# Scale and shift, squares and f16 rounding on VectorE and GpSimd in the iterations beside the head

### What does this kernel compute?

```python
h = layer_norm(x @ fc0_w + fc0_b, ln0_g, ln0_b)
for i in range(4):
    h = layer_norm(spectral_conv(h, w1[i], w2[i]) + conv(h, conv_w[i]) + conv_b[i], ln_g[i], ln_b[i])
    if i < 3:
        h = gelu(h)
# the head
h = gelu(h @ fc1_w + fc1_b)
h = gelu(h @ fc2_w + fc2_b)
h = (h @ fc3_w + fc3_b)[..., 0]
# then a class token, window attention, 8 experts top 2, linear attention, 8 experts top 1
```

### Which lines change?

In iterations 17 to 19 gain and shift are applied by VectorE (`last_state`, one tensor_scalar in place), the squares of slots 18 and 19 are computed by VectorE (`late_square`, one tensor_tensor), and the rounding to f16 by GpSimd (a copy ahead of its subtraction in `low_h`). The semaphores are the same; one wait of the convolution at (19, 0) now asks for one deviation more.

```diff
--- before.py
+++ after.py
@@ -305,6 +305,7 @@
     STACK_AT = {2: (0, 3), 4: (1, 0), 5: (1, 1), 7: (1, 2)}
 
     PAIRS = NCH * WQ // 2
+    HEAD_FROM = FORWARD + 1
 
 
     CONV_STEPS, LATE_STEPS = 5, 7
@@ -502,7 +503,7 @@
                 pe.wait_ge(s["x_split"], g + 1)
             if 8 * g + t >= 2:
 
-                pe.wait_ge(s["dev_ready"], 8 * g + t - (1 if t == 0 or g <= FORWARD + 1 else 0))
+                pe.wait_ge(s["dev_ready"], 8 * g + t - (1 if g <= FORWARD + 1 or (g, t) == (FORWARD + 2, 0) else 0))
             if P == 0:
                 product(conv_bank(g, t)[:],
                         lambda e: fc0_w[:, (e * NCH + t) * 128:(e * NCH + t + 1) * 128],
@@ -817,13 +818,13 @@
             for t in range(NCH):
                 for f in first_takes(g, t):
                     half_high(g + 2, f)
-                if g >= 0:
+                if 0 <= g < HEAD_FROM:
                     gelu(g, t)
                 if t in TAKE_Y_AT and has_forward(g - 1):
                     spec_y_high(g - 1, TAKE_Y_AT[t][0])
-                if g >= 0:
+                if 0 <= g < HEAD_FROM:
                     high_h(g, t)
-                if following:
+                if following and g < HEAD_FROM:
                     square(g + 1, t)
                 if has_forward(g - 2) and not has_last_modes(g - 2) and t == 2:
                     take_mix(g - 2, 0)
@@ -890,6 +891,26 @@
             d = dev_chunk(g, t)
             dve.tensor_tensor(d, d, scale[n % SCALES][:], ALU.mult).then_inc(s["normed"], 1)
 
+        def last_state(g, t):
+
+            dve.wait_ge(s["normed"], 8 * g + t + 1)
+            if (g, t) == (HEAD_FROM, 0):
+
+                dve.wait_ge(s["gelu_done"], 8 * g)
+            chunk = dev_chunk(g, t)
+            dve.tensor_scalar(chunk, chunk, gain[:, LAYERS:LAYERS + 1], shift[:, LAYERS:LAYERS + 1],
+                              ALU.mult, ALU.add).then_inc(s["gelu_done"], 1)
+
+        def late_square(g, t):
+
+            dve.wait_ge(s["dev_ready"], 8 * g + t + 1)
+            if (g, t) == (HEAD_FROM + 1, 0):
+
+                dve.wait_ge(s["square_ready"], 8 * g)
+            dve.wait_ge(s["var_added"], 8 * g + t + 1 - SQ)
+            dve.tensor_tensor(squares[:, (t % SQ) * CHUNK:(t % SQ + 1) * CHUNK], dev_chunk(g, t), dev_chunk(g, t),
+                              ALU.mult).then_inc(s["square_ready"], 1)
+
         def spec_y_low(g, f):
             dve.wait_ge(s["fy_high"], A_FILLS * g + f + 1)
             dve.tensor_tensor(spec_y_view(1, f), turn_ps[f % 2][:, 0:8 * 2 * SK].rearrange(
@@ -1016,8 +1037,12 @@
                     normalize(g, t)
                 if following:
                     deviation(g + 1, t)
+                if g >= HEAD_FROM:
+                    last_state(g, t)
                 if t % HALF_NCH == 0:
                     root_ops(g, t, range(2))
+                if following and g >= HEAD_FROM:
+                    late_square(g + 1, t)
                 if t in TAKE_Y_AT and has_forward(g - 1):
                     spec_y_low(g - 1, TAKE_Y_AT[t][0])
                 if has_forward(g - 2) and not has_last_modes(g - 2) and t == 2:
@@ -1101,8 +1126,11 @@
                                    ).then_inc(s["centered"], 1)
 
         def low_h(g, t):
+            state = hidden[g % nq]
+            if g >= HEAD_FROM:
+                pool.wait_ge(s["gelu_done"], 8 * g + t + 1)
+                pool.tensor_copy(state[:, t * CHUNK:(t + 1) * CHUNK], dev_chunk(g, t)).then_inc(s["h_high"], 1)
             pool.wait_ge(s["h_high"], 8 * g + t + 1)
-            state = hidden[g % nq]
             pool.tensor_tensor(state[:, QCOLS + t * CHUNK:QCOLS + (t + 1) * CHUNK],
                                dev_chunk(g, t),
                                state[:, t * CHUNK:(t + 1) * CHUNK], ALU.subtract
```

### Where does the old version spend its time?

One profiled execution on the slowest core, in us unless ns is written; L12 is line 12 of the kernel. 1 busy time (PEld: TensorE's weight loads), 2 busy tenths in 40 slices (PEclk: granted clock), 3 DMA queues, 4 the chain that ended last, 5 costly groups with the idle time before them and its releaser, 6 DMA issues.

```text
span 1163.7 us, 31066 instructions; the slowest of 8 cores (1153.4 to 1163.7 us)
## 1 busy us (share of the span) xinstructions
PE 903.9 (78%) x12953; PEld 588.8 (51%) x12953; DVE 578.4 (50%) x1083; ACT 634.5 (55%) x1118; POOL 495.6 (43%) x737
## 2 busy tenths in 40 slices
PE   5339988797879887988899879898793783966847
PEld 2115667676667665766677653332121352545723
DVE  4255556764576555666565542323103567356357
ACT  1246657664665666655666569598890521532230
POOL 3884458843587545676534342223200610420010
PEclk9999589997999999899999889798996555555557
DMA  6277796978796878777877745344412000000000
GB/s 160 61 144 132 172 178 132 164 132 175 162 150 113 162 163 155 164 141 122 149 139 139 140 108 138 93 113 112 118 30 70 1 1 1 1 1 1 1 0 10
DMA packets 216320, 120.67 MB, mean 104 GB/s; under 512 B 183586, under 2 KB 184914, under 8 KB 216180
## 3 DMA queue, kind: packets, MB, share of 16 engines
q1 hardware_dynamic: 216180, 118.68, 50.2%
HBM read 61.60 MB, written 10.89 MB: 62 GB/s over the span
## 4 chain that ended last, share of the span: by engine, by line
PE 42%; ACT 19%; DVE 14%; issue 11%; DMA 7%; POOL 4%; SPq 3%; ACTq 0%; DVEq 0%; POOLq 0%
PE bank L203 17%; ACT dev L739 5%; DVE dev L891 4%; ACT rows L798 3%; DMA rows<-hidden 3%; PE bank L1321 3%; PE bank L629 3%; ACT squares L728 3%; DVE half_inv L873 2%; PE bank L493 2%; PE bank L591 2%; PE bank L616 2%; POOL hidden L1106 1%; DMA scale<-rstd_dram 1%; PE bank L644 1%
## 5 line engine op out<-in xcount | busy, mean ns | idle before, releaser
L1106 POOL TENSOR_TENSOR hidden<-dev,hidden 128x512 f16<-128x512 f32 x160 | 188.8, 1180 | 339.6 <-ACT hidden L745 339.6
L739 ACT ACTIVATE dev<-dev,shift,gain 128x512 f32<-128x512 f32 x160 | 130.8, 817 | 175.8 <-DVE dev L891 175.0
L883 DVE TENSOR_SCALAR dev<-bank,bias 128x512 f32<-128x512 f32 x160 | 119.6, 748 | 196.6 <-PE bank L203 196.0
L891 DVE TENSOR_TENSOR dev<-dev,scale 128x512 f32<-128x512 f32 x160 | 131.0, 819 | 93.2 <-DMA scale<-rstd_dram 92.5
L728 ACT ACTIVATE squares<-dev 128x512 f32<-128x512 f32 x160 | 99.6, 622 | 59.8 <-DVE dev L883 59.5
L203 PE MATMUL bank<-fwd_y,rows 128*128 128x52 f16 x1536 | 104.8, 229 | 15.3 <-DMA rows<-hidden 12.6
L493 PE MATMUL bank<-squares,mean_sel 128*32 128x64 f32 x2560 | 78.1, 246 | 49.3 <-ACT squares L728 46.0
L203 PE MATMUL bank<-hidden,conv_w 128*128 128x512 f16 x384 | 115.4, 412 | 0.0
L203 PE MATMUL bank<-inv_y,half_inv 104*128 104x256 f16 x768 | 114.9, 290 | 0.0
L203 PEld LDWEIGHTS bank<-inv_y,half_inv 104*128 104x128 f16 x768 | 97.7, 147 | 33.1 <-issue 9.1
L203 PEld LDWEIGHTS bank<-fwd_y,rows 128*128 128x128 f16 x1536 | 99.5, 168 | 20.5 <-DMA rows<-hidden 11.1
(11 more groups left out here) (264 smaller groups left out, 1562.4 us busy)
## 6 DMA issues: line engine op xcount, KB each, us to landing
scale<-rstd_dram SPq DMA_DIRECT2D x160, 256.0 KB, 4.1
mix_w<-in_mix_w SPq DMA_DIRECT2D x16, 624.0 KB, 6.3
mix_w<-hidden SPq DMA_DIRECT2D x132, 64.0 KB, 2.0
rstd_dram<-rstd SPq DMA_DIRECT2D x160, 32.0 KB
spec_dram<-stage SPq DMA_DIRECT2D x32, 156.0 KB, 3.3
mixed<-spec_dram SPq DMA_DIRECT2D x16, 312.0 KB, 3.4
variants<-hidden SPq DMA_DIRECT2D x60, 64.0 KB, 2.0
rows<-hidden SPq DMA_TRANSPOSE x128
```

The costliest lines, as they stand in the source:

```text
L739: act.activation(chunk, chunk, ACT.Gelu if 1 <= P < LAYERS else ACT.Identity, bias=shift[:, P:P + 1], scale=gain[:, P:P + 1]).then_inc(s[" ...
L883: dve.tensor_scalar(dev_chunk(g, t), conv_bank(g, t)[:], 1 / W_SCALE, bias[:, P:P + 1], ALU.mult, ALU.add).then_inc(s["dev_ready"], 1)
L891: dve.tensor_tensor(d, d, scale[n % SCALES][:], ALU.mult).then_inc(s["normed"], 1)
L1106: pool.tensor_tensor(state[:, QCOLS + t * CHUNK:QCOLS + (t + 1) * CHUNK], dev_chunk(g, t), state[:, t * CHUNK:(t + 1) * CHUNK], ALU.subtra ...
```

### How long did it take before?

| | |
|---|---|
| time, median of 3 (range) | 1161.81 us (1160.83 to 1166.8) |
| the profiled execution: its time / span | 1165.47 us / 1163.7 us |
| spans of the 8 cores | 1153.4 to 1163.7 us |
| granted clock of the cores | 0.796 to 0.833 |
| busy, share of the span: TensorE / ScalarE / VectorE / GpSimd | 78% / 55% / 50% / 43% |
| iterations 17 to 19 beside the head | about 693 to 842 us |
| the last head alone | about 842 to 872 us |

### What was predicted before the run?

The prediction took ScalarE and TensorE as both nearly full beside the head, with TensorE setting the pace after the change. Gains of 4 us in iteration 19 and 5.5 in 17 and 18, about 9.5, gave 1152.5 us, range 1146 to 1160.

### Faster or slower?

Run time went down by 0.59%.

| | before | changed |
|---|---|---|
| median of 15 runs (range) | 1162.38 us (1157.45 to 1179.95) | 1157.26 us (1150.17 to 1167.92) |
| ratio to before, 95% interval | | 0.9941 [0.9916, 0.9966] |
| the profiled execution: span of the slowest core | 1163.7 us | 1154.4 us |
| median span of the cores of each die | 1158.9 / 1159.5 us | 1149.2 / 1149.3 us |
| busy: TensorE / ScalarE / VectorE / GpSimd | 78 / 55 / 50 / 43% | 78 / 51 / 53 / 45% |

The ratio is a gain of 6.9 us of 1162.4, with an interval from 3.9 to 9.8. It leaves out the slow runs, in which the cores of one die take longer at a lower granted clock, and so is not the ratio of the two medians.

A forecast was written before the change was run, and what follows sets the result against it.

The forecast's parts named there:

- The main cause: Beside the head, 693 to 842 us: 45 us of scale-and-shifts, roundings and squares leave nearly full ScalarE for idle VectorE and GpSimd.
- The last of the three iterations: Iteration 19, 808 to 842 us: nearly the head's work alone, 34 us against the last head's 30, so 4 us go.
- The first two iterations: Iterations 17 and 18: TensorE's 44 us of work against 48 and 52 us taken, counted as 2.5 to 3 us gained each.
- the waits at the head's turn and the spells at the granted clock of 0.5 stay: Iterations 17 and 18: these waits and slow-clock spells remain, so the gain is counted as only 2.5 to 3 us each.
- The 44 us of TensorE's work: Iterations 17 and 18: 16 head pairs at 1.8 us, 28.8, plus eight chunks of 1.31 + 0.59 us, 15.2.
- That TensorE sets the pace once ScalarE is relieved: Iterations 17 to 19: the moved work fits into VectorE's and GpSimd's idle time, and TensorE then sets the pace.
- The costs on the new engines: VectorE gets 40 operations of about 0.75 and 0.8 us, 31 us; GpSimd 24 roundings of at most 1.2 us, 29 us.
- The sum: Over iterations 17 to 19: 4 + 5.5, about 9.5 us gained.
- The way to the other side: VectorE's state and square delay the next deviation; with slow scale loads TensorE keeps clock 0.5 longer: 1169 us; slower 0.06.

### Why was the prediction right in sign and range, and where its terms missed?

**The main cause holds.** The prediction said that the kernel gains because 45 us of work leave ScalarE, which was nearly full beside the head, for engines with room. With the changed kernel and ScalarE given spare jobs of the same kinds and durations (826, 630 and 632 ns), whose results nobody uses, the ratio to before was 1.0018 [0.9996, 1.0041], against 0.9941 [0.9916, 0.9966] for the change. So ScalarE's freed time is the gain, and the earlier or cheaper results of VectorE and GpSimd are none of it that the interval would show.

**The last of the three iterations, forecast 4 us, gave 5.7.** Here TensorE convolves nothing, so there is room for the head to run faster: the stretch between the ends of two heads went from 42.6 to 36.9 us (means of 8 cores in one profiled execution of each kernel, here and below). With only this iteration moved it went to 36.3, and the whole stage, from the first deviation of the tower's slot 18 to the end of the last head, from 184.3 to 177.5 us. The forecast took the last head, which runs alone, as the pace to come, 30 us for 119 matmuls. That measure has the head's start in it, 13 matmuls in 4 us; after it the same head ran 98 matmuls in 24 us. The pace in the middle of this iteration, on the same core, went from 98 matmuls in 28 us to 102 in 24 us. So the mechanism was right and the term too small by 1.7 us.

**The first two iterations, forecast 2.5 to 3 us each, gave 3.0 and -0.4.** The step that failed is "the waits at the head's turn and the spells at the granted clock of 0.5 stay". In the middle of the iteration TensorE did set the pace, as forecast: the chain of waits is mostly matmuls there. But at the turn from one head to the next (from the last deviation of a slot to the taking of the logits) TensorE waits for VectorE to take the logits, and scale and shift and the square now stand ahead of that in VectorE's stream. TensorE's wait went from 1.50 us on every core to 2.92 to 5.40 at the first turn, and from 1.24 on six cores and 2.01 on two to 2.15 on all at the second. On three cores the order of VectorE's stream alone made the 2.92 us of the first turn. On the other five the multiplication by the scale, also ahead of the logits, waited for its load from DRAM as well, for 2.75 to 4.71 us, which it did on no core before.

In the first iteration the stretch without its turn fell by 5.5 us, from 52.2 to 46.7, and the turn took 2.5 of them back, from 5.7 to 8.2. The faster pace was worth more than the forecast and the turn cost what the forecast had put at nothing, so that the 3.0 us met it is luck.

In the second iteration the clock counts as well. Over its stretch the granted clock was 1.00 on three of the cores before, which took 46.8 us, and 0.93 on four others, which took 48.9 to 49.6; in the changed kernel no core kept 1.00 (0.91 to 0.96). Where the granted clock was 0.93 in both kernels, the stretch without its turn went from 45.1 to 43.9 us: the change was worth 1.2 us there, not 2.5 to 3. The longer turn took 0.7 of it, and the lower clock on more cores the rest and some more, so that the mean is 48.6 against 48.2 us. The 44 us of TensorE's work that the forecast set against the 48 us of this iteration were misread as well. They have 0.59 us for each variance sum, from a row at 754.90 us, and from 751 to 757 us the granted clock of that core was 0.50. At full clock the same sum took 0.36 us, which makes the total 42 us, like the 42.7 us that TensorE was busy on a core at 1.00. At 0.93 it was busy for 45.3 of 48.9 us, which left 3.6 us with the turn's wait in them.

Taking the logits ahead of scale and shift brought the first iteration's stretch from 54.9 to 52.9 us and the second's from 48.6 to 48.1. The second turn did not get shorter by it (4.8 and then 5.2 us), since on all 8 cores the multiplication ahead of the logits then waited 1.0 to 5.0 us for its scale load.

**That TensorE sets the pace once ScalarE is relieved: right, but not alone.** Leaving out 4 of the 6 small matmuls of each chunk's spectral product, about 6.6 us of TensorE in the two iterations, was worth 1.7 us without the change and 3.9 us with it. In the second iteration the span from first to last deviation fell by 3.0 us, which is all that TensorE was relieved of there. The turn took 1.3 of them back, because the scale loads came later than the rest: the multiplication ahead of the logits waited 1.26 to 3.59 us for them.

**The costs on the new engines.** VectorE's scale and shift took 578 ns (forecast 750), its square 691 (800) and GpSimd's rounding 806 (at most 1200). Not forecast was what they do to their neighbours: VectorE's multiplication by the scale went from 793 to 1048 ns and GpSimd's subtraction from 1209 to 1388. Neither is in the chain of waits in mid-iteration.

**The sum.** 9.5 us were forecast, the stretches show 8.0, and the timed ratio is 6.9 us with an interval from 3.9 to 9.8. It came out near because a term that was too small stands beside one that was too large. The changed kernel's median of 1157.26 us lies in the range of 1146 to 1160. The way to the other side, slower because VectorE's longer stream and the scale loads hold TensorE back, was real in kind and small: with the spare jobs on ScalarE, where that is all that is left of the change, the stage took 3.0 us more than before. 1.8 of them fell in the last head, where the change moves nothing, at a granted clock of 0.86 against 0.94.

**What stays open.** Why the clock falls behind the turn on some cores and not on others before the change, with the same 1.50 us of waiting on all of them, no run here tells. A longer wait goes with it: over the 8 cores of all 8 kernels traced here, the second iteration's stretch kept a granted clock of 1.00 on 13 of the 28 cores on which TensorE had waited 1.14 to 1.50 us for the logits just before it, and on none of the 36 on which it had waited 1.98 to 7.31 us. The ratios of the parts overlap (0.9928 with only the last iteration moved, 0.9931 with only the first two), so the split rests on the stretches of one execution of each kernel, 8 cores wide. These do not add up exactly: the two parts gained 6.8 and 4.7 us in the stage and the whole 8.0, and stretches in which the code is the same differ by up to 0.8 us between those traces.

### What carries over to other kernels?

Freeing a full engine gains where the next fullest one has room: split the stage by what the second engine does in each part, and expect the gain from the part in which it does least. Before moving work into an engine's idle time, look for the short job in its stream that the bottleneck waits for (here the taking of the logits, once an iteration), and for the load that may come too late once the rest is faster, and put new work behind that job, not ahead. When a change is a few tenths of a per cent, cut the traces of all cores at the same events and compare the stretches, since the time of the whole kernel scatters by more.

### What did the runs show of the hardware?

VectorE and GpSimd hold each other up. In the changed kernel VectorE's multiplication, two inputs in SBUF, took 0.68 to 0.69 us where no job of GpSimd overlapped it (41 times on the 8 cores in this stage), and longer when GpSimd's job began ahead of it (the timeline of core 7, start and duration):

```profile
759.03 1.00 POOL L1132 CAST hidden<-dev 128x512 f16<-128x512 f32 x1 [2.45 <-DVE dev L901]
...
759.49 1.10 DVE L892 TENSOR_TENSOR dev<-dev,scale 128x512 f32<-128x512 f32 x1
...
767.03 1.58 POOL L1134 TENSOR_TENSOR hidden<-dev,hidden 128x512 f16<-128x512 f32 x1
767.52 1.64 DVE L892 TENSOR_TENSOR dev<-dev,scale 128x512 f32<-128x512 f32 x1
```

GpSimd ended at 760.03 and 768.61, and VectorE 0.55 us after that both times, within the rounding of the rows. The two had overlapped for 0.54 and 1.09 us, so the longer overlap brought VectorE no further. In all 128 such cases on the 8 cores VectorE ended 0.54 to 0.55 us after GpSimd. The other way round, GpSimd's subtraction took 1.15 to 1.17 us in 38 of 39 cases without an overlap, and 1.48 to 1.49 us in 71 of 78 where it began behind a multiplication of VectorE. The Trainium skill, in SBUF — State Buffer, section "Who interferes with whom", says that a VectorE instruction with two SBUF inputs contends with a GpSimd instruction that reads SBUF. The same page of the Trainium skill, section "Summary: rules for kernel authors", says that the second of the two to issue is blocked until the first is finished. The trace agrees with both. It is not new with the change, only more frequent: in the kernel before, a multiplication begun at 794.59 us behind a subtraction of GpSimd begun at 794.53 took 1.64 us as well.

The clock of TensorE counts for more than the change is worth in such an iteration: the one with 323 matmuls took 46.83 us at a granted clock of 1.00 and 48.95 at 0.93, on two cores of the same execution of the kernel before, 2.1 us between equal amounts of work.
